# Summing attention scores on ScalarE with an accumulated output instead of on VectorE

## The chip, the cores and the metric

One core of a Trainium2 chip. The metric is device microseconds of one execution of the whole program; the median of several is given. The core has TensorE (matmuls), VectorE, ScalarE, GpSimd and SyncE (which here only issues DMAs). In profile rows they are PE (PEld is its weight loads), DVE, ACT, POOL and SP.

## The reference, cut to what matters

A graph network over 3125 nodes with 64 features and 53125 edges sorted by destination: ten hops of normalised averaging, a weighted layer, three layers of edge attention, and a last layer of three weighted hops. Between these stand layer norms. The change is in the attention:

```
for l in range(3):
    hx = h @ W_node[l]
    ef = relu(edge_attr @ W_e1[l] + b_e1[l]) @ W_e2[l] + b_e2[l]
    xi, xj = hx[dst], hx[src]
    a = sigmoid(relu(concat(xi, xj, edge_attr) @ Wa1[l] + ba1[l]) @ Wa2[l] + ba2[l])
    out = segment_sum(a * (xj + ef), dst) + bias[l]
    out = layer_norm(out, ln_g[l], ln_b[l])
    h = (relu(out) if l < 2 else out) + h
```

`Wa2[l]` has one column, so the score of an edge is a product of 64 numbers with 64 weights, summed. This sum is what the change moves.

## The kernel before, in words

The nodes lie in B = 25 blocks of 128. The edges of a destination block are sorted into J = 26 tiles of 128 edges, one for each source block and one more. `attention` (L2723) runs over 3 layers x 25 blocks x Q = 7 groups (q = 0 to 6): six groups of 4 tiles and a last one of 2 tiles, 525 groups and 1950 tiles in all. Every engine has an instruction order of its own, written out by hand, and the engines meet at counting semaphores; n is the running number of a group.

For a group:

- TensorE, `gather` (L2827): for each tile three matmuls (L2843) fetch the source rows of `node_parts` and three (L2846) the destination rows, with one-hot matrices from `hot_in`, one matmul for each bf16 part, and L2849 adds the edge attributes. A tile's result lies in `edge_ps` (PSUM, two buffers by s): 64 columns for the edge part, 64 for the score's hidden part, 64 for the neighbour. It signals `gathered`.
- VectorE, `score` (L3047): L3053 takes the relu of the 64 hidden columns and multiplies by `Wa2` for the whole group into `scored` (signals `weighed`); L3058 sums each tile's 64 columns into `logit` (signals `scored_done`).
- ScalarE, `group` (L2932): waits for `weighed`, copies the neighbour part to `edge` (L2938), writes the relu of the edge part beside it (L2939, signals `edge_done`), waits for `scored_done`, and takes the sigmoid (L2941, signals `att_done`).
- VectorE, `weigh` (L3060): one instruction a tile (L3066) makes the one-hot of the destinations times the attention. In its order `weigh` of group n stands behind `score` of group n+1.
- TensorE, `z` (L2856): sums `edge` times the weighted one-hot of the whole block in `z_ps`. It runs LAG = 3 groups behind `gather`, so the order is gather(n), z(n-3), gather(n+1).

Once a block: behind the group of q = 2 of the next block ScalarE's `take` copies `z_ps` (L2946); at q = 3 TensorE's `fold` multiplies it by a matrix (L2870); at q = 4 VectorE's `take` adds the bias.

Once a pair of blocks: VectorE's `norm` in five parts is spread between groups. Parts 0 to 2 stand behind the weighing at q = 4, 5, 6 of one block, parts 3 and 4 at q = 2, 3 of the next block. Between parts 2 and 3 GpSimd's `root` refines the inverse root (L3006 to L3012, after L3099). Part 4 ends with `h_pair` (L3114). In layers one and two TensorE then turns `h_pair` (L2874, at q = 4, behind z), ScalarE copies the turned rows (L2951), TensorE multiplies them into the next layer's table (L2879, at q = 5), ScalarE copies it (L2956) and GpSimd's `split` (L3016) writes the three bf16 parts. The last two pairs of a layer are handled inside block 0 of the next layer, where TensorE has to wait for their parts before its groups.

Buffers: `edge_ps` and `scored` have two slots, `logit`, `edge`, `weighted_hot` seven. TensorE's gather of group n therefore waits for two things, that group n-2's scores and its edge parts have been taken:

```
since(pe, scored_done, n - 1)
since(pe, edge_done, n - 1)
```

Of the kernel before, what the change touches and what calls it, by code (L numbers as in the profile page):

```python
# [5 lines left out]
ALU = mybir.AluOpType  # L6
ACT = mybir.ActivationFunctionType
AX = mybir.AxisListType
# [5 lines left out]
P = 128  # L14
D = 64
# [11 lines left out]
def since(engine, sem, value):  # L27

    if not isinstance(value, int) or value > 0:
        engine.wait_ge(sem, value)  # L30
# [2692 lines left out]
def attention(nc, g, S):  # L2723
# [4 lines left out]
    RB, LAG = 7, 3  # L2728
# [4 lines left out]
    with ExitStack() as ctx:  # L2733
# [6 lines left out]
        hot_in = sb("hot_in", [P, 2, 2 * J * P], BF16)  # L2740
        attr_in = sb("attr_in", [P, 2, Q * P], BF16)
        scored = sb("scored", [P, 2, 4, D])
        logit = sb("logit", [P, RB, 4])
        att = sb("attention", [P, RB, 4])
        edge = sb("edge", [P, RB, 4, P])
# [80 lines left out]
        def _(pe):  # L2826
            def gather(l, b, r, q, turn):  # L2827
                n = (l * B + b) * Q + q
                s = (r + q) % 2
                if q == 0:  # L2830
                    pe.wait_ge(landed[r], turn * 32 + 32)
                if isinstance(b, int) and b == 0:
                    pe.wait_ge(parts_done, l * PAIRS + min(2 * q + 2, PAIRS))
                since(pe, scored_done, n - 1)
                since(pe, edge_done, n - 1)
                parts = node_parts[:, l % 2]
                of = lambda m, k, cols: parts[:, m, k, cols] if isinstance(m, int) else \
                    parts[:, bass.ds(m, 1), k, cols].rearrange("p o c -> p (o c)")
                for t in range(tiles_of(q)):
                    j = 4 * q + t  # L2840
                    place = edge_ps[:, s, t, :]
                    for k in range(3):
                        nc.tensor.matmul(place[:, D:3 * D], hot_at(r, 0, j), of(j if j < B else b, k, slice(D, 3 * D)),  # L2843
                                         start=(t % 2 == 0 and k == 0), stop=False, skip_group_check=True)
                    for k in range(3):
                        nc.tensor.matmul(place[:, D:2 * D], hot_at(r, 1, j), of(b, k, slice(0, D)),  # L2846
                                         start=False, stop=False, skip_group_check=True)
                for t in range(tiles_of(q)):
                    mm = nc.tensor.matmul(edge_ps[:, s, t, 0:2 * D], attr_in[:, r, q * P:(q + 1) * P], w.attr[:, t, l, :], start=False,  # L2849
                                          stop=(t % 2 == 1), skip_group_check=True)  # L2850
                mm.then_inc(gathered, 1)
                if q == Q - 1:
                    pe.wait_ge(gathered, n + 1)
                    pe.sem_inc(read, 1)
# [75 lines left out]
        @block.scalar  # L2930
        def _(act):
            def group(l, b, r, q):  # L2932
                n = (l * B + b) * Q + q
                s = (r + q) % 2
                k = tiles_of(q)
                act.wait_ge(weighed, n + 1)
                since(act, z_done, n - RB + 1)
                nc.scalar.copy(edge[:, q, 0:k, 0:D], edge_ps[:, s, 0:k, 2 * D:3 * D])  # L2938
                nc.scalar.activation(edge[:, q, 0:k, D:2 * D], edge_ps[:, s, 0:k, 0:D], ACT.Relu).then_inc(edge_done, 1)  # L2939
                act.wait_ge(scored_done, n + 1)  # L2940
                nc.scalar.activation(att[:, q, 0:k], logit[:, q, 0:k], ACT.Sigmoid, bias=w.ba2[:, l:l + 1]).then_inc(att_done, 1)  # L2941

            def take(l, b, r):
                act.wait_ge(z_done, (l * B + b) * Q + Q)
                since(act, out_done, l * B + b - 1)
                nc.scalar.copy(z_sb[:, r, :], z_ps[:, r, 0:P]).then_inc(z_taken, 1)  # L2946

            def take_turned(p, slot, at, n, ring):
                act.wait_ge(turned, n + 1)
                since(act, tabled, n - ring + 1)  # L2950
                nc.scalar.copy(h_t[0:D, slot, 0:size(p) * P], at[0:D, 0:size(p) * P]).then_inc(turned_sb, 1)  # L2951

            def take_table(p, slot, at, n, ring):
                act.wait_ge(tabled, n + 1)
                since(act, parts_done, n - ring + 1)
                nc.scalar.copy(table[:, slot, 0:size(p), :].rearrange("p m c -> p (m c)"), at[:, 0:size(p) * 3 * D]).then_inc(tabled_sb, 1)  # L2956

            def turned_later(l, p):
                take_turned(p, 0, node_ps, (l + 1) * PAIRS + p, 1)

            def table_later(l, p):
                take_table(p, 0, node_ps, (l + 1) * PAIRS + p, 1)

            def body(l, b, r, turn, i):
                fixed = isinstance(b, int)
                before = None if fixed and l == 0 and b == 0 else (l - 1, B - 1) if fixed and b == 0 else (l, b - 1)
                for q in range(Q):
                    if q == Q - 1 and before and fixed and b == 0:
                        turned_later(l - 1, PAIRS - 1)
                        table_later(l - 1, PAIRS - 1)  # L2970
                    group(l, b, r, q)
                    if q == LAG - 1 and before:
                        take(*before, 1 - r)
                    if q in (2, 3) and fixed and b == 0 and l > 0:
                        (turned_later if q == 2 else table_later)(l - 1, PAIRS - 2)
                    if q in (4, 5) and not fixed and r == (l + 1) % 2 and l < L - 1:
                        (turned_later if q == 4 else table_later)(l, i - 1)

            def high_part(p):
                act.wait_ge(tabled_sb, p + 1)  # L2980
                nc.scalar.copy(some(node_parts[:, 0, :, 0, :], p, size(p)), table[:, p % 2, 0:size(p), :]).then_inc(high, 1)

            for p in range(PAIRS + 1):
                if p < PAIRS:
                    take_turned(p, p % 2, z_ps[:, p % 2, :], p, 2)
                if p:
                    take_table(p - 1, (p - 1) % 2, (node_ps, out_ps)[(p - 1) % 2], p - 1, 2)
                    high_part(p - 1)
            for l in range(L):
                layer(act, l, body)  # L2990
            take(L - 1, B - 1, (L + B) % 2)
# [54 lines left out]
        def _(dve):  # L3046
            def score(l, b, r, q):  # L3047
# [5 lines left out]
                nc.vector.scalar_tensor_tensor(out=scored[:, s, 0:k, :], in0=edge_ps[:, s, 0:k, D:2 * D], scalar=0.0,  # L3053
                                               in1=w.wa2[:, l, :].unsqueeze(1).broadcast_to([P, k, D]),
                                               op0=ALU.max, op1=ALU.mult).then_inc(weighed, 1)
                dve.wait_ge(weighed, n + 1)
                since(dve, att_done, n - RB + 1)
                nc.vector.tensor_reduce(logit[:, q, 0:k], scored[:, s, 0:k, :], AX.X, ALU.add).then_inc(scored_done, 1)  # L3058

            def weigh(l, b, r, q):  # L3060
                n = (l * B + b) * Q + q
# [362 lines left out]
```

## Time and profile before

| | |
|---|---|
| median of 3 runs | 3062.42 us (3058.4 to 3063.3) |
| profiled execution, its time | 3067.29 us |
| its span | 3062.3 us |
| attention stage in it | about 1496 to 2700 us |
| busy over the span | TensorE 80%, weight loads 72%, VectorE 67%, ScalarE 28%, GpSimd 20% |
| L3058, sum of the scores | 525 instructions, 210.5 us, mean 401 ns |
| L3053, scores | 525 instructions, 211.2 us, mean 402 ns |
| L3066, weighted one-hots | 1950 instructions, 564.4 us, mean 351 ns |

Times of rows are counted from the start of the span. An instruction's duration runs to the end of its last write, so the next one on the same engine can start before it has ended; the distance of two starts says what an instruction holds back. A bracket at the end of a row is idle time of the engine just before it and what ended it. The timeline merges neighbouring instructions of one kind (x4).

### The profile page before, as it was taken

Reading aid. Unit: us, or ns where it says so; the run is one execution under the profiler, and the core shown is the slowest. Engines: PE = TensorE matmul, PEld = TensorE weight load, DVE = VectorE, ACT = ScalarE, POOL = GpSimd, SP = SyncE. Lnnn points to the kernel's source line nnn. Section 1 sums busy time; section 2 is a strip of 40 time slices with the busy share of each in tenths; the row PEclk is TensorE's granted clock in tenths of the full one; section 3 lists DMA queues with packets and bytes.
Section 4 is the critical chain, followed back from the end, with each engine's and each line's share of the span. In section 5 each row is a group of like instructions: output and inputs, shape, how many; then the busy total and the mean of one; then the engine's idle time right before and its main releaser. Section 6 shows DMA issues by size and latency. Waiting matters only on the chain. (4 is left out here: it accounts for less than half of the span.)

```text
span 3062.3 us, 85211 instructions
## 1 busy us (share of the span) xinstructions
PE 2448.9 (80%) x31941; PEld 2202.3 (72%) x31942; DVE 2063.4 (67%) x5176; ACT 842.3 (28%) x2428; POOL 613.9 (20%) x1022
## 2 busy tenths in 40 slices
PE   2011488888699999957799998999998999938996
PEld 2011488878699999942799998999997999923445
DVE  6899899999444444321788887788887998830002
ACT  0000378888000000000434333333333333300001
POOL 0077777771000000000012112111211010000000
PEclk7555689999799999979799999999999999969996
DMA  1255366676000000058233332333332333248871
GB/s 49 80 162 160 107 219 226 219 237 226 23 2 2 2 2 2 1 229 343 98 121 114 124 126 102 128 126 123 114 122 99 131 137 136 102 175 361 343 316 40
DMA packets 119318, 415.61 MB, mean 136 GB/s; under 512 B 32508, under 2 KB 57912, under 8 KB 96312
## 3 DMA queue, kind: packets, MB, share of 16 engines
q1 hardware_dynamic: 49954, 319.48, 27.7%
q10 hardware_dynamic: 55846, 91.91, 8.4%
q0 software_dynamic: 13312, 1.30, 0.6%
q8 instruction: 151, 2.47, 0.3%
q14 instruction: 55, 0.45, 0.0%
HBM read 318.82 MB, written 93.79 MB: 135 GB/s over the span
## 5 line engine op out<-in xcount | busy, mean ns | idle before, releaser
L2863 PE MATMUL e_z_ps<-e_weighted_hot,e_edge 128*128 128x128 f32 x3900 | 555.9, 284 | 29.8 <-PE e_edge_ps L2849 15.5
L3066 DVE TENSOR_SCALAR e_weighted_hot<-iota_free,att_dst_loc,e_attention 128x128 f32<-128x128 f32 x1950 | 564.4, 351 | 1.2 <-ACT e_attention L2941 0.6
L2843 PE MATMUL e_edge_ps<-e_node_parts,e_hot_in 128*128 128x128 bf16 (+1 forms) x5850 | 540.7, 220 | 11.2 <-POOLq L3032 10.4
L2863 PEld LDWEIGHTS e_z_ps<-e_weighted_hot,e_edge 128*128 128x128 f32 x3900 | 481.3, 193 | 41.3 <-issue 23.9
L2846 PE MATMUL e_edge_ps<-e_node_parts,e_hot_in 128*128 (+1 forms) x5850 | 490.5, 193 | 0.0
L2047 POOL DMA_INDIRECT bucket_slots<-sent_rec,sent_index x416 | 427.2, 1027 | 271.6 <-DVE sent_index L2099 145.0
L2843 PEld LDWEIGHTS e_edge_ps<-e_node_parts,e_hot_in 128*128 128x128 bf16 x5850 | 395.5, 99 | 21.6 <-POOLq L3032 11.8
L2938 ACT COPY e_edge<-e_edge_ps 128x256 f32<-128x256 f32 (+1 forms) x525 | 187.6, 357 | 718.8 <-DVE e_scored L3053 669.4
L2846 PEld LDWEIGHTS e_edge_ps<-e_node_parts,e_hot_in 128*128 128x128 bf16 x5850 | 357.6, 98 | 0.0
L2335 PE MATMUL chip_hop_ps<-fast_parts_even,counts_on_chip 128*128 128x192 bf16 x3125 | 266.0, 249 | 36.4 <-DVE fast_parts_even L2353 25.9
L2335 PEld LDWEIGHTS chip_hop_ps<-fast_parts_even,counts_on_chip 128*128 128x128 bf16 x3125 | 262.9, 99 | 39.4 <-issue 30.5
L3053 DVE SCALAR_TENSOR_TENSOR e_scored<-e_edge_ps,att_wa 128x256 f32<-128x256 f32 (+1 forms) x525 | 211.2, 402 | 81.4 <-PE e_edge_ps L2849 73.0
L2383 DVE TENSOR_REDUCE fast_hop_total<-chip_hop_ps 128x320 f32<-128x960 f32 x50 | 57.9, 1158 | 301.6 <-PE chip_hop_ps L2335 301.6
L2335 PE MATMUL chip_hop_ps<-fast_parts_odd,counts_on_chip 128*128 128x192 bf16 x3125 | 258.6, 246 | 0.0
L2335 PEld LDWEIGHTS chip_hop_ps<-fast_parts_odd,counts_on_chip 128*128 128x128 bf16 x3125 | 257.9, 98 | 0.0
L3058 DVE TENSOR_REDUCE e_logit<-e_scored 128x4 f32<-128x256 f32 (+1 forms) x525 | 210.5, 401 | 46.8
L2485 PE MATMUL by_norm_acc<-by_norm_rows,last_scaled_even 128*64 128x512 f32 (+1 forms) x700 | 150.6, 572 | 59.4 <-DMA by_norm_rows<-weight_rows 58.6
L2939 ACT ACTIVATE e_edge<-e_edge_ps 128x256 f32<-128x256 f32 (+1 forms) x525 | 196.5, 374 | 0.0
L2849 PE MATMUL e_edge_ps<-att_w_attr,e_attr_in 128*128 128x128 bf16 x1950 | 196.1, 220 | 0.0
L2155 DVE TENSOR_TENSOR build_hots<-build_held_ps,build_recs 128x1024 bf16<-128x1024 f32 x150 | 182.6, 1217 | 15.8 <-PE build_weight_ps L2286 15.5
L2286 PE MATMUL build_weight_ps<-build_src_w,build_dst_f 128*128 128x128 f32 x1200 | 185.0, 301 | 6.2 <-ACT build_dst_f L2210 5.7
L3006 POOL TENSOR_TENSOR e_newton<-e_inv 128x2 f32<-128x2 f32 (+1 forms) x117 | 23.1, 198 | 776.1 <-DVE e_inv L3099 762.2
(300 smaller groups left out, 3252.0 us busy)
## 6 DMA issues: line engine op xcount, KB each, us to landing
e_hot_in<-hot_rows SPq DMA_DIRECT2D x75, 1664.0 KB, 6.5
by_norm_rows<-weight_rows SPq DMA_DIRECT2D x57, 1600.0 KB, 21.2
by_weight_rows<-weight_rows SPq DMA_DIRECT2D x25, 1600.0 KB, 23.3
hot_rows<-build_hot_out ACTq DMA_DIRECT2D x150, 256.0 KB
weight_rows<-build_w_out ACTq DMA_DIRECT2D x150, 256.0 KB
send_keys<-key_rows SPq DMA_DIRECT2D x16, 1664.0 KB
e_attr_in<-attr_cols SPq DMA_DIRECT2D x75, 224.0 KB, 7.0
bucket_slots<-sent_rec,sent_index POOLq DMA_INDIRECT x416
```

Of the source, the lines that this page charges most:

```text
L2047: nc.gpsimd.indirect_dma_start(out=g.bucket_slots[:, :], out_offset=bass.IndirectOffsetOnAxis(ap=g.index[:, c:c + 1], axis=0), in_=g.rec[: ...
L2286: mm = nc.tensor.matmul(weight_ps[:, u % 2, to * P:(to + 1) * P], dst_at(b, of)[:, t, :], src_at(b, of)[:, t, :], start=(k == 0), stop=(k ...
L2335: mm = nc.tensor.matmul(ps[:, place(m + (p + q) % 2 * 8)], counts[:, q * G + m, k * P:(k + 1) * P], parts[p][:, k, :, :].rearrange("p t d ...
L2843: nc.tensor.matmul(place[:, D:3 * D], hot_at(r, 0, j), of(j if j < B else b, k, slice(D, 3 * D)), start=(t % 2 == 0 and k == 0), stop=Fals ...
L2846: nc.tensor.matmul(place[:, D:2 * D], hot_at(r, 1, j), of(b, k, slice(0, D)), start=False, stop=False, skip_group_check=True)
L2849: mm = nc.tensor.matmul(edge_ps[:, s, t, 0:2 * D], attr_in[:, r, q * P:(q + 1) * P], w.attr[:, t, l, :], start=False, stop=(t % 2 == 1), s ...
L2863: mm = nc.tensor.matmul(z_ps[:, r, 0:P], edge[:, q, t, :], weighted[:, q, t, :], start=(q == 0 and t == 0), stop=(4 * q + t == J - 1))
L2938: nc.scalar.copy(edge[:, q, 0:k, 0:D], edge_ps[:, s, 0:k, 2 * D:3 * D])
L2939: nc.scalar.activation(edge[:, q, 0:k, D:2 * D], edge_ps[:, s, 0:k, 0:D], ACT.Relu).then_inc(edge_done, 1)
L3053: nc.vector.scalar_tensor_tensor(out=scored[:, s, 0:k, :], in0=edge_ps[:, s, 0:k, D:2 * D], scalar=0.0, in1=w.wa2[:, l, :].unsqueeze(1).br ...
L3058: nc.vector.tensor_reduce(logit[:, q, 0:k], scored[:, s, 0:k, :], AX.X, ALU.add).then_inc(scored_done, 1)
L3066: ins = nc.vector.tensor_scalar(weighted[:, q, t, :], g.iota_free[:, :], w.dst_loc[:, bass.ds(tile, 1)], att[:, q, t:t + 1], ALU.is_equal, ...
```

## The change

The sum over a tile's 64 columns goes from VectorE to ScalarE. VectorE's one instruction for the four (or two) tiles of a group is gone, with its two waits. ScalarE, behind its two copies of the group, now runs one ACTIVATE (Copy) a tile, which writes its 64 columns to a new tile `spent` that nobody reads and the sum of them to `logit`. The last of a group signals `scored_done`, for which ScalarE then waits before its sigmoid. TensorE's gather waits for `weighed` in place of `scored_done`, since only L3053 reads the hidden columns; VectorE's `score` still waits for `scored_done` of group n-2 before it overwrites `scored`.

```diff
--- before.py
+++ after.py
@@ -2740,6 +2740,7 @@
         hot_in = sb("hot_in", [P, 2, 2 * J * P], BF16)
         attr_in = sb("attr_in", [P, 2, Q * P], BF16)
         scored = sb("scored", [P, 2, 4, D])
+        spent = sb("spent", [P, 4, D])
         logit = sb("logit", [P, RB, 4])
         att = sb("attention", [P, RB, 4])
         edge = sb("edge", [P, RB, 4, P])
@@ -2831,7 +2832,7 @@
                     pe.wait_ge(landed[r], turn * 32 + 32)
                 if isinstance(b, int) and b == 0:
                     pe.wait_ge(parts_done, l * PAIRS + min(2 * q + 2, PAIRS))
-                since(pe, scored_done, n - 1)
+                since(pe, weighed, n - 1)
                 since(pe, edge_done, n - 1)
                 parts = node_parts[:, l % 2]
                 of = lambda m, k, cols: parts[:, m, k, cols] if isinstance(m, int) else \
@@ -2937,6 +2938,9 @@
                 since(act, z_done, n - RB + 1)
                 nc.scalar.copy(edge[:, q, 0:k, 0:D], edge_ps[:, s, 0:k, 2 * D:3 * D])
                 nc.scalar.activation(edge[:, q, 0:k, D:2 * D], edge_ps[:, s, 0:k, 0:D], ACT.Relu).then_inc(edge_done, 1)
+                for t in range(k):
+                    ins = nc.scalar.activation(spent[:, t, :], scored[:, s, t, :], ACT.Copy, accum_out=logit[:, q, t:t + 1])
+                ins.then_inc(scored_done, 1)
                 act.wait_ge(scored_done, n + 1)
                 nc.scalar.activation(att[:, q, 0:k], logit[:, q, 0:k], ACT.Sigmoid, bias=w.ba2[:, l:l + 1]).then_inc(att_done, 1)
 
@@ -3053,9 +3057,6 @@
                 nc.vector.scalar_tensor_tensor(out=scored[:, s, 0:k, :], in0=edge_ps[:, s, 0:k, D:2 * D], scalar=0.0,
                                                in1=w.wa2[:, l, :].unsqueeze(1).broadcast_to([P, k, D]),
                                                op0=ALU.max, op1=ALU.mult).then_inc(weighed, 1)
-                dve.wait_ge(weighed, n + 1)
-                since(dve, att_done, n - RB + 1)
-                nc.vector.tensor_reduce(logit[:, q, 0:k], scored[:, s, 0:k, :], AX.X, ALU.add).then_inc(scored_done, 1)
 
             def weigh(l, b, r, q):
                 n = (l * B + b) * Q + q
```

## Rows read from the trace of the kernel before

**Rows 1.** Windows, layers one and three: busy of TensorE, weight loads, VectorE, ScalarE, GpSimd.
```profile
1520.00:1890.00 370.00, 357.23 (x5652) 348.75 (x5651) 328.72 (x1111) 145.26 (x543) 65.22 (x190) 1.00 0.34 124
2340.00:2680.00 340.00, 333.13 (x5385) 328.19 (x5383) 305.39 (x1068) 133.01 (x502) 28.67 (x132) 1.00 0.35 125
```

**Rows 2.** Timeline of TensorE, layer one, its folding matmuls: start, duration.
```profile
1785.90 0.33 PE L2870 MATMUL e_out_ps<-att_w_sum,e_sums_turned 128*128 128x64 f32 x2
...
1800.82 0.33 PE L2870 MATMUL e_out_ps<-att_w_sum,e_sums_turned 128*128 128x64 f32 x2
...
1817.23 0.33 PE L2870 MATMUL e_out_ps<-att_w_sum,e_sums_turned 128*128 128x64 f32 x2
```

**Rows 3.** Waits of the stage, then of layers one, two: total us, times, longest.
```profile
PE e_z_ps L2863 <- PE e_edge_ps L2849: 15.5, 52, 0.3
...
PE e_edge_ps L2843 <- ACT e_edge L2939: 0.8, 1, 0.8
...
PE e_node_ps L2874 <- DVE e_h_pair L3114: 5.0, 11, 0.6
...
PE e_node_ps L2874 <- DVE e_h_pair L3114: 4.4, 11, 0.4
```

**Rows 4.** Timeline, layer one, around one wait of TensorE for `h_pair`.
```profile
1800.80 0.42 DVE L3053 SCALAR_TENSOR_TENSOR e_scored<-e_edge_ps,att_wa 128x256 f32<-128x256 f32 x1
...
1801.34 0.42 DVE L3058 TENSOR_REDUCE e_logit<-e_scored 128x4 f32<-128x256 f32 x1
...
1801.68 1.11 DVE L3066 TENSOR_SCALAR e_weighted_hot<-iota_free,att_dst_loc,e_attention 128x128 f32<-128x128 f32 x4
...
1802.23 1.11 PE L2863 MATMUL e_z_ps<-e_weighted_hot,e_edge 128*128 128x128 f32 x8
...
1803.73 0.38 PE L2874 MATMUL e_node_ps<-ident,e_h_pair 128*64 128x128 f32 x2 [0.40 <-DVE e_h_pair L3114]
```

**Rows 5.** Timeline of ScalarE, layer one: full group, turned rows, table, two-tile group.
```profile
1804.21 0.37 ACT L2938 COPY e_edge<-e_edge_ps 128x256 f32<-128x256 f32 x1 [2.04 <-DVE e_scored L3053]
1804.48 0.39 ACT L2939 ACTIVATE e_edge<-e_edge_ps 128x256 f32<-128x256 f32 x1
1804.76 0.30 ACT L2941 ACTIVATE e_attention<-e_logit,att_ba 128x4 f32<-128x4 f32 x1
1804.95 0.36 ACT L2951 COPY e_h_turned<-e_node_ps 64x256 f32<-64x256 f32 x1
...
1807.02 0.48 ACT L2956 COPY e_table<-e_node_ps 128x384 f32<-128x384 f32 x1
...
1824.78 0.27 ACT L2938 COPY e_edge<-e_edge_ps 128x128 f32<-128x128 f32 x1 [1.57 <-DVE e_scored L3053]
1824.94 0.28 ACT L2939 ACTIVATE e_edge<-e_edge_ps 128x128 f32<-128x128 f32 x1
```

**Rows 6.** Timeline of VectorE, build stage: an accumulated output, two small plain instructions.
```profile
125.30 0.23 DVE L1892 TENSOR_SCALAR_CACHE_REDUCE chunks_begun<-edges_so_far 25x32 f32<-25x32 f32 x1
125.47 0.07 DVE L1892 DVE_READ_ACCUMULATOR chunks_begun<-edges_so_far 25x1 f32 x1
...
227.57 0.19 DVE L2095 SCALAR_TENSOR_TENSOR send_row_f<-send_place_i,send_tile_of 128x26 f32<-128x26 int32 x1
227.67 0.18 DVE L2097 TENSOR_TENSOR send_extra_f<-send_place_i,send_to_extra 128x26 f32<-128x26 int32 x1
```

**Rows 7.** Timeline, boundary of layers one and two; last row: end of layer three.
```profile
1885.03 0.28 PE L2849 MATMUL e_edge_ps<-att_w_attr,e_attr_in 128*128 128x128 bf16 x2
...
1886.91 0.29 DVE L3053 SCALAR_TENSOR_TENSOR e_scored<-e_edge_ps,att_wa 128x128 f32<-128x128 f32 x1
...
1888.66 0.17 DVE L3099 TENSOR_SCALAR e_inv<-e_inv 128x2 int32<-128x2 int32 x1
...
1895.18 0.38 PE L2874 MATMUL e_node_ps<-ident,e_h_pair 128*64 128x128 f32 x2 [2.14 <-DVE e_h_pair L3114]
...
2693.95 0.29 DVE L3102 TENSOR_TENSOR e_normed<-e_normed,e_inv 128x128 f32<-128x128 f32 x1 [4.71 <-POOLq L3014]
```

## The prediction

> **What bounds the kernel now.** I read in this order: the busy shares by stretch, the matmul that closes each block, the waits, then single timelines.
>
> The change touches only the attention stage, about 1496 to 2700 us of the span. In the interior of its first layer TensorE is busy 357.2 of 370 us and VectorE 328.7 (89%); in the third layer 333.1 and 305.4 of 340. ScalarE is busy 39% [rows 1]. So two engines are nearly full, and the busy shares don't say which one sets the pace.
>
> The folding matmul L2870 does: TensorE issues it once a block. It comes 14.92 us after the last one in a block without table work and 16.41 us in one with it, 31.33 us a pair, 15.66 us a block on average [rows 2]. The third layer makes no tables, so all its blocks are of the 14.92 us kind. The waits say what of this is idle. TensorE waits 0.3 us 52 times for its own last L2849 (the `gathered` wait behind a block's last group, which the change leaves). In the interiors of layers one and two it waits for VectorE's `h_pair` 22 times, 5.0 + 4.4 = 9.4 us [rows 3]. Beyond these TensorE runs without a break: it is the bound, VectorE a close second that makes it wait once a pair.
>
> One such wait: VectorE starts the score at 1800.80, the sum at 1801.34, the weighing at 1801.68; TensorE ends z(1) at 1803.34 and can turn `h_pair` only at 1803.73, after 0.40 us idle [rows 4].
>
> **The change, part by part.** *VectorE loses 525 sums (L3058).* A sum holds the next instruction back 0.34 us, and the score ahead of it, no longer read by its own engine, lets it go some 0.1 to 0.2 us sooner (0.54 us from score to sum) [rows 4]. I take 0.45 us a group. TensorE is the bound, so the 525 x 0.45 are not gained. Only what VectorE made TensorE wait for is:
>
> - The 22 `h_pair` waits. They are 0.43 us each (9.4 / 22), and `h_pair` lies behind at least two sums of the same block (q = 2 and 3), so 0.9 us earlier. **Minus 9.4 us**: a wait can't give back more than itself.
> - Two layer boundaries. The last group of a layer has been gathered at 1885.31 (1885.03 + 0.28), but VectorE comes to it at 1886.91, 1.6 us late, and the instruction that starts GpSimd's root (L3099) at 1888.66. TensorE then idles 2.14 us for `h_pair` [rows 7]. Three sums (q = 4, 5, 6) lie in that backlog; the weighing and norm part that have to follow the gathered group remain, so I take 1.2 us of the 1.6. The next pair's chain (block 24's, in the next layer's block 0) loses one sum more, 0.4 us. 2 x (1.2 + 0.4): **minus 3.2 us**.
> - The end of the third layer has the same chain: VectorE waits 4.71 us for the root [rows 7], and all of the tail is behind it. **Minus 1.2 us**.
>
> *ScalarE gains 1950 ACTIVATEs of 64 columns with an accumulated output.* No row shows this on ScalarE. Back to back, its copy leads the next instruction by 0.27 us at 256 columns and by 0.16 at 128 [rows 5]: 0.053 us less for 64, so 0.107 without accumulation. On VectorE the one accumulating instruction is followed by a second one, an accumulator read. It ends 0.24 us after the first one's start (125.47 + 0.07 - 125.30), where two plain small instructions are 0.10 apart [rows 6]: the read adds 0.14. The same on ScalarE gives 0.107 + 0.14 = **0.25 us a tile**. Lower bound: the read costs only the issue part of the line through the two points (0.16 - 2 x 0.053 = 0.053), so 0.16. Upper bound: nothing overlaps, a 64-column ACTIVATE of 0.23 us (0.28 less 0.05) and a read as long as an ACTIVATE's fixed part, about 0.20, so 0.43. I take 0.25 as it copies an accumulator read that the trace has, and both bounds borrow something else.
>
> The Trainium skill (ScalarE: Activation LUTs, What ACT_TABLE_LOAD costs) prices an immediate ACTIVATE at 186 ns plus 0.833 ns a column and the overlap of two at 93 ns; 64 columns would then be 0.146 us apart instead of 0.107, and the tile 0.29 us, an estimate by that page. ScalarE would then have 13.7 us of work a block in the third layer, still under TensorE's 14.92.
>
> *Does ScalarE fit?* A full group now takes 0.27 + 0.28 + 0.19 from copy, ACTIVATE and sigmoid to the next instruction [rows 5], 0.74 us. I add 0.14 because the sigmoid must now wait for ScalarE's own last sum: the 0.10 that an end lies behind the next possible start (0.37 - 0.27) and 0.04 for the semaphore. Six full groups 5.28; the two-tile one 0.16 + 0.17 + 0.19 + 0.14 = 0.66; `take` 0.27: 6.2 us a block, 6.6 where the turned rows and the table (0.36 + 0.48 a pair) come in [rows 5]. With 26 tiles at 0.25 = 6.5: 12.7 us in the third layer against 14.92, 13.1 in the others against 15.45 (15.66 without the wait). 85%: ScalarE stays hidden behind TensorE. The cover is gone at (14.92 - 6.2) / 26 = **0.335 us a tile**.
>
> *Delay of the attention values.* From the score's end: 0.04, copy and ACTIVATE 0.55, sums 1.0, own wait 0.14, sigmoid 0.30: 2.0 us, where before it was 0.9. VectorE weighs group n only after score n+1, a group period later (2.2 us, about 14.92 over 6.5 plus the folding matmul), so this hides; in the shorter groups VectorE waits 0.3 us, which z, three groups behind (LAG), doesn't see. Counted from the end of the gather of q = 2, `take` ends at 0.5 (score) + 2.0 - 0.1 + 0.3 = 2.7 us, and TensorE folds one period and a z later, 2.2 + 1.1 (1.11 in [rows 4]) = 3.3. The turned rows are there 2.8 us after the gather of q = 4, and the table matmuls want them at 3.3 or later.
>
> *The moved waits.* TensorE's gather now waits for `weighed`, earlier than `scored`: nothing lost. `edge_done` of group n-2 comes as before unless ScalarE is full. VectorE's score now waits for ScalarE's sums of n-2, a period early. Only at the start does it cost: there TensorE already waits 0.8 us for ScalarE's `edge` [rows 3], behind it one more group of sums, 4 x 0.25 + 0.14: **plus 1.1 us**. The extra tile and its writes take nobody's place. SyncE's and GpSimd's queues are not touched.
>
> **Sum.** -9.4 - 3.2 - 1.2 + 1.1 = -12.7 us. The profiled execution took 3067.3 us (span 3062.3, 5.0 outside it): 3054.6 in its terms. It lies 4.9 us above the median of the three runs, and I put the difference on the median: 3062.4 - 12.7 = **3049.7 us**, 0.4% faster. I call 0.2% (6 us) what a measurement can tell from no change.
>
> **Rivals.**
>
> *ScalarE becomes the bound (slower), chance 0.20.* Its place is every block, its price the tile's time over 0.335 us. At 0.39 a block is 6.2 + 10.1 = 16.3 us in layer three (+1.4 x 25) and 16.7 in the others (+1.1 x 50): about +88, 3150 us. At the upper bound 0.43 (17.4 and 17.8): +2.5 x 25 + 2.1 x 50 = +168, 3230 us. For it: the price is unseen, and serial execution of ACTIVATE and read would give it. Against it: every pair of ScalarE instructions in the rows overlaps by 0.1 us, and VectorE's read starts before its ACTIVATE's like has ended (0.17 after a start of 0.23). The Trainium skill has a rule for this rival (ScalarE: Activation LUTs, Rules for kernel authors): adds belong on VectorE. So far VectorE's single 256-column sum, 0.34 us, against 1.0 us here bears it out for the work, not for the bound.
>
> *Nothing measurable, chance 0.15.* At 0.32 to 0.35 us a tile ScalarE is just full: the `h_pair` waits come back as waits for `edge`, VectorE's gain is used up, 3057 to 3068 us, about 3062. The same comes if the `h_pair` wait hangs on something other than VectorE's backlog. GpSimd's root speaks little for that: VectorE doesn't wait for it inside a layer.
>
> *A table load for each Copy, chance 0.01.* Sigmoid and Relu alternate now with no reload, so I see no reason for it; two loads a group would be over 1000 us.
>
> **Chances.** The forecast, 3045 to 3056 us for itself, has 0.64; with it faster 0.64, same 0.15, slower 0.21. The low end is 3040: all layer-boundary idle that hangs on VectorE (2.14 rather than 1.2) and some luck. The high end must leave out little of the slower case: at 0.36 us a tile the sum is 15.6 against 14.92 and 16.0 against 15.66, +0.7 x 25 + 0.3 x 50 = +33, so 3100 covers up to 0.365. Range 3040 to 3100.
>
> **What the new profile would show.** Right: TensorE's waits for `h_pair` inside the layers gone, blocks with table work 16.0 us instead of 16.41, blocks of 14.92 unchanged; ScalarE's instruction after each 64-column ACTIVATE, with 0.25 us from tile to tile; ScalarE busy some 80%; VectorE waiting for matmuls in nearly every group. Wrong: folding matmuls over 15 us apart in the third layer and TensorE waiting for `edge`; then the tile's price is the failed step. If the waits are gone and the time is not less, the boundary terms or the clock are.

## The result and the profile after

Timed beside each other, the kernel before took 3063.24 us (median of 8 runs, 3058.40 to 3067.10) and the changed one 3071.89 us (8 runs, 3068.51 to 3075.16). The ratio is 1.0027, 95% interval 1.0016 to 1.0038: some 8 us slower (0.3%), where the prediction had 13 us faster. The profiled execution took 3074.93 us (span 3069.6).

**ScalarE is not the bound.** The same windows as [rows 1], of the kernel after (the columns are those of that group): ScalarE doubles, from 145.3 to 305.3 us of 370 (83%) and from 133.0 to 281.4 of 340 (83%), and VectorE falls from 328.7 to 273.8 and from 305.4 to 250.6.

```profile
1520.00:1890.00 370.00, 361.93 (x5646) 351.76 (x5644) 273.76 (x944) 305.32 (x1778) 62.59 (x187) 1.00 0.34 121
2340.00:2680.00 340.00, 332.82 (x5279) 323.65 (x5276) 250.62 (x895) 281.39 (x1655) 28.86 (x132) 1.00 0.35 125
```

**A sum costs what was forecast.** The timeline of ScalarE after, layer one, the end of one full group: each tile is an ACTIVATE and a read of the accumulator.

```profile
1800.53 0.26 ACT L2942 ACTIVATE e_spent<-e_scored 128x64 f32<-128x64 f32 x1
1800.67 0.20 ACT L2942 ACTIVATION_READ_ACCUMULATOR e_spent<-e_scored 128x1 f32 x1
1800.77 0.25 ACT L2942 ACTIVATE e_spent<-e_scored 128x64 f32<-128x64 f32 x1
...
1801.24 0.25 ACT L2942 ACTIVATE e_spent<-e_scored 128x64 f32<-128x64 f32 x1
1801.39 0.19 ACT L2942 ACTIVATION_READ_ACCUMULATOR e_spent<-e_scored 128x1 f32 x1
1801.61 0.30 ACT L2945 ACTIVATE e_attention<-e_logit,att_ba 128x4 f32<-128x4 f32 x1
```

From tile to tile it is 0.24 us (1800.53 to 1800.77; 1800.53 to 1801.24 is three of them). The durations, 0.25 and 0.20, add up to 0.45, but half of that overlaps. The sigmoid starts 0.22 us behind the start of the last read, where another tile would start at 0.10, so the wait for the own sum adds 0.12, and 0.14 on average.

**The folding matmul tells where the time went.** Timeline of TensorE after, its folding matmuls (L2871 is the L2870 of before), layer one, then two from layer three.

```profile
1789.11 0.43 PE L2871 MATMUL e_out_ps<-att_w_sum,e_sums_turned 128*128 128x64 f32 x2
...
1804.31 0.43 PE L2871 MATMUL e_out_ps<-att_w_sum,e_sums_turned 128*128 128x64 f32 x2
...
1820.45 0.43 PE L2871 MATMUL e_out_ps<-att_w_sum,e_sums_turned 128*128 128x64 f32 x2
...
2489.20 0.43 PE L2871 MATMUL e_out_ps<-att_w_sum,e_sums_turned 128*128 128x64 f32 x2
...
2504.39 0.43 PE L2871 MATMUL e_out_ps<-att_w_sum,e_sums_turned 128*128 128x64 f32 x2
```

The folds are now 15.20 us apart in a block without table work and 16.14 in one with it, 31.34 a pair against 31.33 in [rows 2]: one kind lost 0.28, the other gained 0.27. Layer three, which has only the first kind, lost 0.28 us in nearly every block (15.19 for 14.91).

**The new wait.** Waits of TensorE and its weight loads over the stage: total us, times, longest. The first row is of the kernel before, the rest of the kernel after; they answer to [rows 3].

```profile
PE e_node_ps L2874 <- DVE e_h_pair L3114: 22.3, 26, 4.7
```

```profile
PE e_z_ps L2864 <- PE e_edge_ps L2850: 12.1, 39, 0.3
...
PE e_node_ps L2875 <- DVE e_h_pair L3115: 7.6, 4, 2.8
...
PEld e_out_ps L2871 <- ACT e_sums_turned L2950: 14.1, 67, 0.7
```

The waits for `h_pair` inside the layers are gone: of 26 over the stage (22.3 us) the 4 at the layer boundaries are left. In their place the weight load of the fold waits 67 times, 0.2 us each, for the copy of ScalarE's `take`. (TensorE's wait of 0.3 us ahead of z is not new. It comes once a block in all these kernels, 73 times before and 74 after, at the same place; the rows name its own L2849, VectorE's one-hots or ScalarE's `edge` for it by turns.) One of the 67 and its like before, as the two timelines have it in layer three. Before:

```profile
2498.50 0.39 PE L2849 MATMUL e_edge_ps<-att_w_attr,e_attr_in 128*128 128x128 bf16 x4
...
2500.19 0.27 ACT L2946 COPY e_sums_turned<-e_z_ps 128x128 f32<-128x128 f32 x1
...
2500.24 0.39 PE L2849 MATMUL e_edge_ps<-att_w_attr,e_attr_in 128*128 128x128 bf16 x4
...
2500.41 0.97 PEld L2863 LDWEIGHTS e_z_ps<-e_weighted_hot,e_edge 128*128 128x128 f32 x8
2500.47 1.11 PE L2863 MATMUL e_z_ps<-e_weighted_hot,e_edge 128*128 128x128 f32 x8
...
2501.30 0.30 PEld L2870 LDWEIGHTS e_out_ps<-att_w_sum,e_sums_turned 128*128 128x128 f32 x2
...
2501.41 0.33 PE L2870 MATMUL e_out_ps<-att_w_sum,e_sums_turned 128*128 128x64 f32 x2
...
2501.58 0.33 PE L2843 MATMUL e_edge_ps<-e_node_parts,e_hot_in 128*128 128x128 bf16 x3
```

And after:

```profile
2501.30 0.39 PE L2850 MATMUL e_edge_ps<-att_w_attr,e_attr_in 128*128 128x128 bf16 x4
...
2503.04 0.39 PE L2850 MATMUL e_edge_ps<-att_w_attr,e_attr_in 128*128 128x128 bf16 x4
...
2503.21 0.97 PEld L2864 LDWEIGHTS e_z_ps<-e_weighted_hot,e_edge 128*128 128x128 f32 x8
2503.27 1.11 PE L2864 MATMUL e_z_ps<-e_weighted_hot,e_edge 128*128 128x128 f32 x8
...
2503.89 0.30 ACT L2945 ACTIVATE e_attention<-e_logit,att_ba 128x4 f32<-128x4 f32 x1
2504.09 0.24 ACT L2950 COPY e_sums_turned<-e_z_ps 128x128 f32<-128x128 f32 x1
...
2504.39 0.30 PEld L2871 LDWEIGHTS e_out_ps<-att_w_sum,e_sums_turned 128*128 128x128 f32 x2 [0.20 <-ACT e_sums_turned L2950]
2504.39 0.43 PE L2871 MATMUL e_out_ps<-att_w_sum,e_sums_turned 128*128 128x64 f32 x2
...
2504.66 0.33 PE L2844 MATMUL e_edge_ps<-e_node_parts,e_hot_in 128*128 128x128 bf16 x3
```

Count both from the end of the gather of q = 2 (start of its last row plus 0.39): 2498.89 and 2501.69. Before, the copy has landed 1.57 us behind it (2500.46) and the weight load starts 2.41 behind it: 0.84 us of slack. After, the copy lands at 2.64 (2504.33), since the four sums stand ahead of the sigmoid and `take`. The load would want it at 2.41 again and gets it at 2.70. That is the whole cost: the load starts 0.29 us later, and from its start to the first matmul of the next gather it is 0.28 us before (2501.30 to 2501.58) and 0.27 after (2504.39 to 2504.66), so a block grows by 0.28. Two rows seem to say something else. The bracket has only 0.20 us, since it counts from the end of z's last load (2503.21 + 0.97), while in the kernel before the fold's load starts 0.08 ahead of the end of z's last one (2501.30 for 2500.41 + 0.97). And the fold's matmuls last 0.43 us instead of 0.33 because their row now begins with the load and not 0.11 behind it.

**The boundary of layers** moved nearly as forecast. Timeline after, between layers one and two, to be held against [rows 7]:

```profile
1888.23 0.28 PE L2850 MATMUL e_edge_ps<-att_w_attr,e_attr_in 128*128 128x128 bf16 x2
...
1889.22 0.29 DVE L3057 SCALAR_TENSOR_TENSOR e_scored<-e_edge_ps,att_wa 128x128 f32<-128x128 f32 x1
...
1890.78 0.17 DVE L3100 TENSOR_SCALAR e_inv<-e_inv 128x2 int32<-128x2 int32 x1
```

VectorE comes to the last group 0.7 us late instead of 1.6, and starts the root 2.27 us behind the last gather instead of 3.35: 1.1 us sooner, where the prediction took 1.2.

**The sum, counted between folds.** From the first to the last folding matmul it is 1177.6 us in the profile of before and 1179.5 after. But the profile of before has two long boundaries (49.8 and 48.4 us over the last folds of a layer and the first of the next); two kernels below with before's block lengths (e4_wait_only and e9_before_early) have 48.1 and 47.4 on average and 1174.2 and 1174.1 in all. Against those the change costs 5.3 us, and 1.05 more ahead of the first fold: +6.4, between the timed +8 of this run and the +5 of a second one (e7_after_again). Its parts can be measured with e5_early_copies below, which has the same sums on ScalarE but no late copy, and 1159.8 us between folds: the late copies cost 1179.5 - 1159.8 = 19.7 us, and what VectorE no longer holds up gives 14.3 back (1174.1 to 1159.8), of which 10.4 in the 22 waits for `h_pair` and 3.6 at the boundaries and the end. The stages that the edit doesn't touch scatter from profile to profile by as much as the effect (the first gather of the stage comes between 1490.7 and 1500.2 us), so the count between folds says more than two spans.

### The profile page after: what moved, and what is told of

It is laid out like the page before. It is cut to its first block and busy times, and to the rows that moved or that the text cites. A ratio compares the mean times of both kernels' runs of the same rounds, so it can differ in the third digit from the quotient of the medians.

```text
span 3069.6 us, 88068 instructions
## 1 busy us (share of the span) xinstructions
PE 2469.7 (80%) x31941; PEld 2212.6 (72%) x31942; DVE 1891.1 (62%) x4651; ACT 1347.1 (44%) x6328; POOL 612.6 (20%) x1022
## 5 line engine op out<-in xcount | busy, mean ns | idle before, releaser
L2047 POOL DMA_INDIRECT bucket_slots<-sent_rec,sent_index x416 | 427.0, 1027 | 271.9 <-DVE sent_index L2099 145.3
L2942 ACT ACTIVATE e_spent<-e_scored 128x64 f32<-128x64 f32 x1950 | 471.1, 254 | 0.0
L2942 ACT ACTIVATION_READ_ACCUMULATOR e_spent<-e_scored 128x1 f32 x1950 | 387.1, 199 | 0.0
```

Source lines behind the costliest of these rows:

```text
L2047: nc.gpsimd.indirect_dma_start(out=g.bucket_slots[:, :], out_offset=bass.IndirectOffsetOnAxis(ap=g.index[:, c:c + 1], axis=0), in_=g.rec[: ...
L2942: ins = nc.scalar.activation(spent[:, t, :], scored[:, s, t, :], ACT.Copy, accum_out=logit[:, q, t:t + 1])
```

## The experiments

Ratios are to the kernel before, timed on the same chip, with 95% intervals. "Between folds" is the time from the first to the last folding matmul in the profile; the last column is the distance of two folds without and with table work between them, the latter in layer one. Diffs are cut to the lines that the text speaks of.

| | median us | ratio | interval | between folds | block plain / with table |
|---|---|---|---|---|---|
| after (e7_after_again) | 3067.38 | 1.0015 | 1.0007 to 1.0024 | 1179.2 | 15.19 / 16.15 |
| e1_take_early | 3059.35 | 0.9999 | 0.9988 to 1.0011 | 1168.8 | 14.91 / 16.27 |
| e2_late_take | 3083.43 | 1.0078 | 1.0057 to 1.0099 | 1196.6 | 15.32 / 16.37 |
| e3_no_sum | 3046.67 | 0.9951 | 0.9932 to 0.9971 | 1156.3 | 14.91 / 15.83 |
| e4_wait_only | 3061.18 | 1.0003 | 0.9992 to 1.0015 | 1174.2 | 14.91 / 16.35 |
| e5_early_copies | 3047.08 | 0.9948 | 0.9935 to 0.9961 | 1159.8 | 14.91 / 15.88 |
| e6_fold_later | 3055.80 | 0.9973 | 0.9962 to 0.9984 | 1165.9 | 14.97 / 16.10 |
| e8_sums_twice | 3373.42 | 1.1013 | 1.0995 to 1.1031 | 1477.3 | 19.4 on average in layer three |
| e9_before_early | 3062.69 | 0.9991 | 0.9980 to 1.0002 | 1174.1 | 14.91 / 16.36 |
| e10_early_again | 3052.39 | 0.9955 | 0.9942 to 0.9969 | 1159.9 | 14.91 / 15.88 |

**e1_take_early.** The changed kernel, `take` moved ahead of the sums of its group:

```diff
                 nc.scalar.activation(edge[:, q, 0:k, D:2 * D], edge_ps[:, s, 0:k, 0:D], ACT.Relu).then_inc(edge_done, 1)
+                if between:
+                    take(*between)
                 for t in range(k):
```

> The changed kernel, but in the group of q = 2 ScalarE's take (the copy of z_ps for the folding matmul) stands ahead of the four sums instead of behind the sigmoid. Theory A (the fold waits for a take that the sums have made late): TensorE's wait for the take is gone, folding matmuls are 14.9 us apart in the third layer instead of 15.19, 75 x 0.28 = 21 us less than the changed kernel, about 0.995 of the kernel before. Theory B (ScalarE is too full, or its many instructions slow the others): the same work is there, so the time stays at 1.003 of the kernel before. Theory C (something outside the stage): also 1.003.

Measured: the wait of the fold is gone and layer three is back at 14.91 us, but the whole stands at 0.9999 and not at 0.995. Up to its last fold the stage is some 4 us shorter than in e4_wait_only (5.4 between folds less 1.0 at the start), 0.9986, which lies just outside the interval of the timing; that difference stays open. Blocks with table work stayed at 16.27 us. The waits of its weight loads over the stage have a line with 24 waits that the kernel after had only 3 times:

```profile
PEld e_node_ps L2880 <- ACT e_h_turned L2957: 7.9, 24, 0.6
```

Its timeline shows one of them, in layer one:

```profile
1803.18 0.39 PE L2850 MATMUL e_edge_ps<-att_w_attr,e_attr_in 128*128 128x128 bf16 x4
...
1803.89 0.29 DVE L3115 SCALAR_TENSOR_TENSOR e_h_pair<-e_normed,att_h 128x128 f32<-128x128 f32 x1 [0.21 <-DVE e_normed L3110]
1804.38 0.42 DVE L3057 SCALAR_TENSOR_TENSOR e_scored<-e_edge_ps,att_wa 128x256 f32<-128x256 f32 x1 [0.19 <-DVE e_h_pair L3115]
...
1804.43 0.38 PE L2875 MATMUL e_node_ps<-ident,e_h_pair 128*64 128x128 f32 x2
...
1804.91 0.37 ACT L2939 COPY e_edge<-e_edge_ps 128x256 f32<-128x256 f32 x1 [0.89 <-DVE e_scored L3057]
...
1806.54 0.30 ACT L2947 ACTIVATE e_attention<-e_logit,att_ba 128x4 f32<-128x4 f32 x1
1806.74 0.35 ACT L2957 COPY e_h_turned<-e_node_ps 64x256 f32<-64x256 f32 x1
...
1807.14 0.62 PEld L2880 LDWEIGHTS e_node_ps<-att_w_table,e_h_turned 65*128 65x128 f32 x4 [0.28 <-ACT e_h_turned L2957]
```

It is the same mechanism a second time. TensorE has turned `h_pair` by 1804.81, but ScalarE's copy of it stands behind the sums and the sigmoid of the group of q = 4 and lands at 1807.09, after 0.28 us of waiting by the table's weight load. Here the group itself is late too: its gather ends at 1803.57, but VectorE first finishes `h_pair` and scores it only from 1804.38, 0.81 us behind. In the changed kernel the late fold had hidden this: TensorE comes to that gather later, VectorE scores it 0.36 us behind its end, and the copy lands 0.05 us ahead of the start of the load.

**e2_late_take.** The kernel before, with the late `take` alone: five sums of a constant ahead of it once a block, nothing else.

```diff
                     if q == LAG - 1 and before:
+                        for t in range(5):
+                            nc.scalar.activation(spent[:, t, :], g.iota_free[:, 0:D], ACT.Copy, accum_out=spilled[:, t:t + 1])
                         take(*before, 1 - r)
```

> The kernel before, VectorE's sums kept, with five ACTIVATEs of 64 columns with accumulated output (of a constant, into a tile nobody reads) on ScalarE ahead of the take alone, 74 of the 525 groups. Theory A: the take comes 5 x 0.24 = 1.2 us later, as in the changed kernel, and TensorE's fold waits in every block: +0.28 us x 75 = +21 us, less up to 22 x 0.28 = 6 us where VectorE catches up with the h_pair in that time: 1.005 to 1.007. Theory B (total load): ScalarE has 1.2 us more a block of 15, it is far from full, no change (1.000).

Measured 1.0078 (1.0057 to 1.0099), just above the range expected. Waits of its weight loads over the stage:

```profile
PEld e_out_ps L2872 <- ACT e_sums_turned L2948: 23.2, 73, 0.7
```

And two neighbouring folds of its timeline, layer three:

```profile
2497.06 0.43 PE L2872 MATMUL e_out_ps<-att_w_sum,e_sums_turned 128*128 128x64 f32 x2
...
2512.34 0.43 PE L2872 MATMUL e_out_ps<-att_w_sum,e_sums_turned 128*128 128x64 f32 x2
```

A copy made later by 1.2 us (five sums) costs 0.4 us in every block of layer three. In blocks with table work it costs nothing: there the late fold only uses up the idle time that the wait for `h_pair` has otherwise (16.37 for 16.36, and the 22 waits inside the layers are gone).

**e3_no_sum.** The changed kernel without the sum of the scores on either engine. It leaves out that sum, so its result is another: the sigmoid reads the first product of each edge instead, and VectorE's score waits for the sigmoid of group n-2 where it waited for the sum (not shown).

```diff
-                for t in range(k):
-                    ins = nc.scalar.activation(spent[:, t, :], scored[:, s, t, :], ACT.Copy, accum_out=logit[:, q, t:t + 1])
-                ins.then_inc(scored_done, 1)
-                act.wait_ge(scored_done, n + 1)
-                nc.scalar.activation(att[:, q, 0:k], logit[:, q, 0:k], ACT.Sigmoid, bias=w.ba2[:, l:l + 1]).then_inc(att_done, 1)
+                nc.scalar.activation(att[:, q, 0:k], scored[:, s, 0:k, 0], ACT.Sigmoid, bias=w.ba2[:, l:l + 1]).then_inc(att_done, 1)
```

> The sum of the scores is left out on both engines: the sigmoid reads the first of the 64 products. This is what the change could give at most. Theory A: no wait for h_pair inside the layers, shorter layer boundaries, fold not late: the predicted terms without the cost at the start, -9.4 - 3.2 - 1.2 = -14 us, 0.9955. If TensorE was kept back by VectorE more than the waits show, it is less than 0.990; if the sums on VectorE cost nothing, 1.000.

Measured 0.9951. This is what taking the sum off VectorE gives while nobody pays for it: 15 us by the ratio, 18 between folds, against the 13.8 of the prediction's three gains.

**e4_wait_only.** The kernel before with the new wait of TensorE (`weighed` for `scored_done`) and the unused tile. 

> The kernel before with the new unused tile and with TensorE's gather waiting for weighed instead of scored_done, nothing else. All theories but C: 1.000 (within 0.1%). Theory C (the new tile moves other tiles, or the wait costs): 1.001 to 1.003, which would be the part of the changed kernel's time that its attention stage does not show.

Measured 1.0003: these two parts do nothing.

**e5_early_copies.** e1_take_early with the copy of the turned rows ahead of the sums too, where a block makes a table:

```diff
-                    group(l, b, r, q, (*before, 1 - r) if q == LAG - 1 and before else None)
+                    early = None
+                    if q == LAG - 1 and before:
+                        early = lambda: take(*before, 1 - r)
+                    if q == 4 and not fixed and r == (l + 1) % 2 and l < L - 1:
+                        early = lambda: turned_later(l, i - 1)
+                    group(l, b, r, q, early)
```

> The changed kernel with two of ScalarE's copies issued ahead of the four sums of their group instead of behind the sigmoid: the copy of the finished aggregate (as in e1_take_early) and, in blocks that also make a table, the copy of the turned rows. Theory A (what slows the changed kernel is copies that land late for TensorE, because the sums stand ahead of them): e1_take_early took away the wait of the fold and left one of 0.28 us plus an exposed weight load of the table's first matmul, 24 times, and its table blocks took 16.27 us against 15.80 in e3_no_sum; with the turned rows taken early the table blocks come to 15.8 to 15.9 and the whole to 0.996 (0.994 to 0.998) of the kernel before, 8 to 12 us faster. Theory B (the table blocks are slow because VectorE runs later when it has to wait for the sums of the group before it weighs, and the turned rows only happen to be waited for): the wait for the turned rows goes, the table blocks stay at 16.2, and the whole stays at 1.000 of the kernel before.

Measured 0.9948, and 0.9955 when repeated (e10_early_again): 14 to 16 us faster than the kernel before by the ratios, 14.3 between folds: theory A. Waits of its weight loads over the stage; both copies now cost only the few waits that the kernel before has too:

```profile
PEld e_node_ps L2880 <- ACT e_h_turned L2957: 1.3, 2, 0.6
PEld e_out_ps L2871 <- ACT e_sums_turned L2952: 0.7, 1, 0.7
```

In its timeline, two folds with table work between them:

```profile
1791.33 0.33 PE L2871 MATMUL e_out_ps<-att_w_sum,e_sums_turned 128*128 128x64 f32 x2
...
1807.21 0.33 PE L2871 MATMUL e_out_ps<-att_w_sum,e_sums_turned 128*128 128x64 f32 x2
```

15.88 us, and the fold's row is 0.33 long again. This kernel is faster than the one before and the changed one.

**e6_fold_later.** The changed kernel with ScalarE's order as it is and TensorE's fold one gather later:

```diff
                     gather(l, b, r, q, turn)
+                    if q == LAG + 1 and before:
+                        fold(*before, 1 - r)
                     if q >= LAG:
                         z(l, b, r, q - LAG)
                     elif before:
                         z(*before, 1 - r, Q - LAG + q)
-                    if q == LAG and before:
-                        fold(*before, 1 - r)
```

> The changed kernel with ScalarE's order left alone and TensorE's fold moved behind the next gather, about 1.2 us later. Theory A (the fold asks for the aggregate's copy 0.2 us before it lands): the 67 waits of the fold for ScalarE go, the layer-three blocks fall from 15.19 back to 14.91 us, and the whole is 0.28 x 73 = 20 us less from those, minus what the table blocks then lose to the wait that e1_take_early uncovered: as e1_take_early, 1.000 (0.998 to 1.001) of the kernel before. Theory B (ScalarE's load as such sets the pace of the changed kernel and the wait of the fold is where it shows): the wait goes elsewhere, blocks stay at 15.19, and the ratio stays at 1.003.

Measured 0.9973 (0.9962 to 0.9984), better than the 0.998 to 1.001 expected. The fold no longer waits. In the waits of its weight loads over the stage the turned rows show up as in e1_take_early:

```profile
PEld e_node_ps L2880 <- ACT e_h_turned L2955: 6.2, 26, 0.6
```

So the cost of the change was two dates at which TensorE asks for something, not ScalarE's load as such: the same load is there in e5 and e6. Blocks with table work are 0.17 us shorter than in e1_take_early (16.10 for 16.27). The wait of their weight load is 0.1 us shorter, about 0.19 for 0.30; the rest stays open.

**e7_after_again.** The changed kernel unedited. 

> The changed kernel once more, unedited, beside the others on one chip. All theories: 1.0027 (1.001 to 1.004) of the kernel before; blocks of 15.19 us in layer three and the 67 waits of the fold again. What it tells is how much of a difference between two profiles is scatter of the stages that the edit does not touch.

Measured 1.0015, the same blocks to 0.01 us, 1179.2 us between folds as against 1179.5. The blocks and the waits repeat; the timings, +8 and +5 us, have overlapping intervals, and the profiles of the stretch speak for some 6.

**e8_sums_twice.** The changed kernel with every sum made twice, the first time into tiles of its own. 

> The changed kernel with the sums of each tile made twice (the second time into a tile of their own), so 26 more sums a block on ScalarE. Theory A (a sum takes 0.24 us of ScalarE from tile to tile, and at one sum a tile ScalarE is not the bound of the stage): ScalarE's work of a block grows from 12.5 by 26 x 0.24 = 6.2 to 18.7 us against the 15.2 of a block now, so it becomes the bound, every block takes 18.7 to 19.3 us, and the whole grows by 75 x 3.5 to 75 x 4.1 = 262 to 308 us, 1.086 to 1.10 of the kernel before. Theory B (ScalarE is at its limit already, as 0.25 + 0.20 us for the two instructions of a sum would have it): 26 x 0.45 = 11.7 us more in every block, 880 us, 1.28.

Measured 1.1013 (1.0995 to 1.1031), 311 us, just above theory A's range and far from B's. The window of layer three:

```profile
2340.00:2680.00 340.00, 278.38 (x3991) 267.80 (x3990) 189.51 (x671) 312.26 (x2127) 39.28 (x138) 0.93 0.27 97
```

TensorE's waits for the copy of `take` over the stage:

```profile
PE e_out_ps L2873 <- ACT e_sums_turned L2954: 145.2, 59, 2.7
```

And two folds of its timeline in layer three:

```profile
2489.36 0.43 PE L2873 MATMUL e_out_ps<-att_w_sum,e_sums_turned 128*128 128x64 f32 x2 [2.06 <-ACT e_sums_turned L2954]
...
2509.24 0.43 PE L2873 MATMUL e_out_ps<-att_w_sum,e_sums_turned 128*128 128x64 f32 x2 [0.86 <-ACT e_sums_turned L2954]
```

ScalarE is busy 92% and is the bound. The shortest blocks are 18.70 us, which is the work that the price gives it (the prediction's 6.2 besides the sums, and 52 x 0.24 = 12.5); the mean in layer three is 19.4, up 4.2 from 15.2. Not all of that is ScalarE's work: its busy time is 18.3 to 18.5 us in every block of layer three, but the granted clock of TensorE, 1.00 in the kernels before and after, is 0.91 in most blocks here, and those take 19.4 to 20.0 us but for the last, while those at 1.00 take 18.7 or 19.2. What a bounding ScalarE looks like is seen here: TensorE idles 2.5 us at a fold (145.2 / 59, on average), not 0.2. The kernel after is not that.

**e9_before_early.** The kernel before with the two copies of e5_early_copies ahead of the sigmoid. 

> The kernel before, its sums still on VectorE, with the same two copies of ScalarE issued ahead of the sigmoid of their group, as in e5_early_copies. Theory A (the gain of e5_early_copies comes from VectorE having less in its queue; the order of the copies only takes back what the sums cost in front of them): the fold does not wait in the kernel before and TensorE's waits in the table blocks are for the VectorE row that makes h, which this edit leaves as it is, so blocks stay at 14.91 and 16.4 us and the whole at 1.000 (0.999 to 1.001) of the kernel before. Theory B (the gain of e5_early_copies is the order of the copies and would come without the change): the table blocks fall to 15.9 us and the whole to 0.995 to 0.996.

Measured 0.9991 (0.9980 to 1.0002). Waits of TensorE over the stage:

```profile
PE e_node_ps L2874 <- DVE e_h_pair L3119: 20.0, 26, 3.5
```

The 26 waits for `h_pair` stand as in the kernel before. The order of the copies is worth nothing while VectorE makes the sums; the gain of e5 takes the change and the order together.

**e10_early_again.** 

> The kernel of e5_early_copies once more, unedited, beside e9_before_early on one chip. Theory A: 0.995 (0.993 to 0.997) of the kernel before, blocks of 14.91 and 15.88 us again. Theory B (0.9948 was in part a lucky profile of the stages that the edit does not touch, by some 4 us): 0.996 to 0.997, with the same blocks.

Measured 0.9955; the blocks repeat to 0.01 us, 1159.9 us between folds for 1159.8.

## Why the prediction was wrong

The time lies inside the stated range, but the forecast was faster and the kernel became slower. Point by point:

- *The price of a tile's sum on ScalarE*, 0.25 us: right in sum, 0.24, but partly by luck. The text had 0.107 us for the ACTIVATE and 0.14 for the accumulator read; they hold back 0.146 and 0.093, and the two errors cancel. That there is a second instruction, as in VectorE's one row, was right. The Trainium skill (ScalarE: Activation LUTs, What ACT_TABLE_LOAD costs) puts an ACTIVATE of 64 columns at 0.239 us, and at 0.146 from one to the next, estimates by its figures; the traces have 0.254 on average (0.25 and 0.26 in the rows above) and 0.146.
- *ScalarE fits*: right. It is busy 83% where "some 80%" stood, and isn't the bound. (The 15.45 and 15.66 us of that paragraph are the wrong way round: 15.66 is the block with the wait in it.) The own wait of the sigmoid, 0.14 us, was right.
- *The 22 waits for `h_pair`*, -9.4 us: right in kind, all 22 are gone. In size it is 0.47 us a pair of blocks (16.35 to 15.88, e4 against e5) for 0.43.
- *Boundaries and the end of layer three*, -4.4 us: right in kind, 0.8 too much. In e5 against e4 and e9 the first boundary is 1.2 us shorter, the second 1.3, the end 1.1, together 3.6. With the 10.4 of the waits that makes 14.0 for the 13.8 forecast.
- *The start*, +1.1 us: TensorE's wait there went from 0.75 to 1.30 us, and the first fold comes 1.05 us later behind the stage's first gather (0.94 in e5, without the late copy): right.
- *The new wait of TensorE for `weighed`*, nothing: right (e4).
- ***"Delay of the attention values"* is the step that failed.** When `take` ends was right: 2.7 us behind the gather of q = 2, and it is 2.64. When it is wanted was wrong: "one period and a z later, 2.2 + 1.1 = 3.3". It is 2.41 for the weight load and 2.52 for the matmul. Four things were off, 0.9 us together. The period of 2.2 is a mean over groups, but between q = 2 and q = 3 TensorE does the z of the previous block's two-tile group (0.50 us from start to start) instead of a full one: the gathers' last matmuls are 1.74 us apart (2498.50 to 2500.24). z starts 0.16 us ahead of the gather's modelled end (2500.47 for 2500.63). It holds the fold back 0.94 us (2500.47 to 2501.41), not its duration of 1.11. And the weight load comes 0.11 sooner still. So the cover was 0.6 us in the text and -0.23 in fact. The rows for it were in the trace of before, in the very timeline quoted above.
- *The turned rows*, "there 2.8 us after the gather of q = 4, wanted at 3.3 or later": wrong too, though it only showed once the fold was mended (e1), and for another reason. The date wanted held: in e1 the load is ready to start 3.29 us behind the gather (1807.14 less 0.28 and 1803.57). The date done didn't: 3.52 (1807.09). The text counts from a score that ends 0.5 us behind the gather; it ends at 1.23 (1804.80), since VectorE makes `h_pair` first.
- *Nothing measurable*, the rival of 0.15, had nearly the right time (3057 to 3068) for a wrong reason; none of the rivals was a copy that comes late for TensorE while every engine has room.
- *What would make it wrong*: the text named folds over 15 us apart in layer three, which came, but tied them to a wait for `edge` and to the price of a tile. The waits were for `e_sums_turned`, and the price was right. For waits gone and no time gained the text named the boundary terms or the clock; neither was it, as the boundaries gave 3.6 of 4.4 and the granted clock is 1.00 in both windows of both kernels. Of the signs of being right, the `h_pair` waits went and blocks with table work came to 16.14 for 16.0; blocks of 14.92 did not stay, and VectorE waits for matmuls in 299 of 525 groups (155 before), not in nearly every one.

The Trainium skill's rule (ScalarE: Activation LUTs, Rules for kernel authors), adds on VectorE, would have given the right sign. The runs don't bear it out as the reason: with the same sums on ScalarE e5 is 0.5% faster.

## What to carry to other kernels

When work is put into an engine's queue, list what stands behind it in that queue and who asks for each, and take both dates, done and wanted, from one timeline at that very place. A mean period doesn't give a slack of tenths where one short group lies between. Then move the short copies that another engine waits for ahead of the new work: here that turned 0.2% slower into 0.5% faster. And after removing a wait, look for the next one that it had hidden.

## What the runs showed of the hardware

- An ACTIVATE with an accumulated output is two instructions on ScalarE. At 64 columns they last 254 and 199 ns on average and hold back the next tile's by 0.24 us, 0.146 for the first and 0.093 for the second. With their number doubled (e8) the shortest blocks, 18.70 us, are as long as this price gives.
- What a late weight load costs is how much later it starts, which is more than the idle time in its bracket. At the fold it starts 0.29 us later for a bracket of 0.20, and the block is 0.28 longer; at the table a bracket of 0.28 goes with blocks 0.39 longer (16.27 in e1 for 15.88 in e5). Loads of this kind otherwise start before the last one has ended, by 0.08 us at the fold, and the bracket counts from that end.
- With TensorE idle some 2.5 us a block (e8) its granted clock was 0.91 in most blocks; in the kernels before and after, where it is nearly full, it was 1.00. The runs don't show more of the cause than this.
